# Routing of a mixture-of-experts layer in batches of 10 and 6 token tiles in place of 8 and 8

## What was changed

One constant is changed, and everything that is derived from it follows.

```diff
@@ -56,7 +56,7 @@
     OVER = 14
     SL = BASE + OVER
     FAR = 2048
-    EARLY = 4
+    EARLY = 5
     T1 = 2 * EARLY
```

## The computation

```python
x = x + tanh(g_xattn[0]) * xattn(layernorm(x), ctx_2048, mask)     # x: 32 x 64 x 256
x = x + tanh(g_ffn[0]) * ffn(layernorm(x), router_w, gate_w, up_w, down_w)

def xattn(h, mem, mem_mask):            # mem: 32 x 64 x 256
    scores = where(mem_mask, h @ mem.T * D ** -0.5, -1e30)
    return softmax(scores) @ mem

def ffn(x, router_w, gate_w, up_w, down_w):     # 8 experts, H = 256, I = 512
    route = sigmoid(x @ router_w)
    best, prob = argmax(route, axis=1), max(route, axis=1)
    for e in range(8):
        h = silu(x @ gate_w[e]) * (x @ up_w[e])
        out += where(best == e, h @ down_w[e], 0)
    return out * prob
```

## The kernel as it stood

| what | value |
|---|---|
| median of 3 timed runs | 156.04 us (156.02 to 157.62) |
| time of the profiled execution | 154.44 us |
| its span in the profile | 152.7 us |
| PE (TensorE matmul) busy | 137.4 us, 90% |
| DVE (VectorE) busy | 110.6 us, 72% |
| ACT (ScalarE) busy | 100.2 us, 66% |
| POOL (GpSimd) busy | 77.8 us, 51% |
| `scores` of the last pair on PE | 33.66 to 34.81 us |
| `smallest` of the first batch on DVE, start to start of the next step | 31.89 to 32.49 us |
| list of slots written (`slot_idx`, DVE) | 46.79 us |
| first gather (POOL) | 47.98 us |
| first expert matmul (PE) | 56.47 us |

### One profiled run, no edit

One profiled execution on the slowest core, in us unless ns is written; L12 is line 12 of the kernel. 1 busy time (PEld: TensorE's weight loads), 2 busy tenths in 40 slices (PEclk: granted clock), 3 DMA queues, 4 the chain that ended last, 5 costly groups with the idle time before them and its releaser, 6 DMA issues.

```text
span 152.7 us, 3121 instructions
## 1 busy us (share of the span) xinstructions
PE 137.4 (90%) x1023; PEld 121.8 (80%) x1023; DVE 110.6 (72%) x286; ACT 100.2 (66%) x229; POOL 77.8 (51%) x120
## 2 busy tenths in 40 slices
PE   7978999997968769989999999999999999999830
PEld 2577999995424449969999999999999999999820
DVE  0836999978888953578878787798798788696420
ACT  3527888885599346688598598598588687754100
POOL 7975465801503877801783783774765206107060
PEclk9999999999999999999999999999999999999997
DMA  3896486599991258845557548548537101002020
GB/s 109 264 341 186 140 252 198 168 275 310 300 315 55 74 189 300 272 144 191 184 178 229 178 135 271 170 128 292 185 105 282 38 0 48 9 4 70 6 75 7
DMA packets 21893, 25.48 MB, mean 167 GB/s; under 512 B 2378, under 2 KB 16722, under 8 KB 21872
## 3 DMA queue, kind: packets, MB, share of 16 engines
q1 hardware_dynamic: 19376, 20.99, 42.7%
q0 software_dynamic: 2048, 4.22, 8.6%
q10 hardware_dynamic: 448, 0.02, 0.2%
HBM read 21.27 MB, written 4.47 MB: 169 GB/s over the span
## 4 chain that ended last, share of the span: by engine, by line
PE 62%; issue 8%; DVE 8%; DMA 7%; ACT 6%; SPq 3%; POOL 3%; POOLq 1%; DVEq 0%
PE pf_u L1248 6%; PE pf_u L1250 5%; PE pf_u L1249 5%; PE pf_g L1250 5%; PE pf_g L1248 5%; PE pf_g L1249 5%; DMA xg<-rows_by_token,slot_idx 4%; PE pf_y L1262 4%; PE pf_y L1264 4%; PE pf_y L1263 4%; PE ps_s L1077 4%; PE ps_r L1110 3%; PE pf_y L1273 3%; DMA row<-in_x 3%; PE ps_w L1062 3%
## 5 line engine op out<-in xcount | busy, mean ns | idle before, releaser
L472 POOL DMA_INDIRECT out<-yo,slot_idx x24 | 24.4, 1019 | 39.6 <-DVE yo L962 36.6
L462 POOL DMA_INDIRECT xg<-rows_by_token,slot_idx x24 | 29.4, 1226 | 13.6 <-issue 7.0
L923 DVE TENSOR_TENSOR w_lo<-w_raw,w_hi 128x1024 fp32r<-128x1024 f32 x24 | 28.6, 1218 | 1.3 <-ACT w_hi L617 1.3
L648 ACT ACTIVATE hT_hi<-h 128x288 fp32r<-128x288 f32 x32 | 14.2, 445 | 21.2 <-DVE h L944 20.8
L617 ACT ACTIVATE w_hi<-w_raw 128x1024 fp32r<-128x1024 f32 x24 | 24.3, 1048 | 0.0
L949 DVE TENSOR_TENSOR hT_lo<-h,hT_hi 128x288 fp32r<-128x288 f32 x32 | 14.9, 464 | 10.7 <-ACT hT_hi L648 9.8
L1248 PE MATMUL pf_u<-fxT_hi,w_hi 128*128 128x288 f32 x64 | 19.7, 307 | 0.3 <-DVE w_lo L923 0.3
L1248 PE MATMUL pf_g<-fxT_hi,w_hi 128*128 128x288 f32 x64 | 19.6, 307 | 0.1
L944 DVE TENSOR_TENSOR h<-sl,pf_u 128x288 f32<-128x288 f32 x32 | 14.4, 450 | 6.5 <-ACT sl L643 3.6
L1250 PE MATMUL pf_u<-fxT_lo,w_hi 128*128 128x288 f32 x64 | 18.9, 296 | 0.0
L1250 PE MATMUL pf_g<-fxT_lo,w_hi 128*128 128x288 f32 x64 | 18.9, 296 | 0.0
(11 more groups left out here) (192 smaller groups left out, 327.1 us busy)
## 6 DMA issues: line engine op xcount, KB each, us to landing
w_raw<-in_gate_w SPq DMA_DIRECT2D x8, 512.0 KB, 4.1
w_raw<-in_up_w SPq DMA_DIRECT2D x8, 512.0 KB
w_raw<-in_down_w SPq DMA_DIRECT2D x8, 512.0 KB, 4.5
row<-in_x SPq DMA_DIRECT2D x8, 256.0 KB, 4.0
ctxT<-in_ctx_t SPq DMA_DIRECT2D x16, 128.0 KB, 3.4
ctx_sb<-in_ctx SPq DMA_DIRECT2D x8, 256.0 KB, 3.1
rows_by_token<-row SPq DMA_DIRECT2D x1, 1032.0 KB, 11.3
rows_by_token<-row SPq DMA_DIRECT2D x1, 774.0 KB, 5.8
```

Source lines behind the costliest of these rows:

```text
L462: pool.indirect_dma_start(xg[0:n, e % XR, b, :], None, table, bass.IndirectOffsetOnAxis(ap=slot_idx[0:n, at:at + 1], axis=0), bounds_check ...
L472: pool.indirect_dma_start(out_v, bass.IndirectOffsetOnAxis(ap=slot_idx[0:n, at:at + 1], axis=0), yo[0:n, e % 2, b, :], None, bounds_check= ...
L923: dve.tensor_tensor(w_lo[:, s, m, :], w_raw[:, e % RAW, m, :], w_hi[:, s, m, :].bitcast(F32), ALU.subtract).then_inc(wlo_ready, 1)
```

## On the chip

The edit cost 2.5% of the run time.

The changed kernel takes 161.06 us (median of 10 runs, 159.6 to 162.72) against 157.39 us for the kernel before in the same comparison (155.88 to 158.74); the ratio is 1.0254 with a 95% interval of 1.0202 to 1.0307. The kernel before had a median of 156.04 us in its first three runs; those three are among the ten, and the ratio applied to that level gives 160.0 us, so a good microsecond of the 161.06 is the level of the later runs and not the change. The forecast was 159.3 us with a range up to 160.4.

What follows compares the result with a forecast made beforehand. Latency was taken to bound the kernel up to the slot list, with TensorE filling the expert stage behind it. Second sum 2.6 plus ScalarE 0.9 gave 3.5 us, trimmed to +3.3 for gaps: 159.3 us, range 158.2 to 160.4.

Steps and rivals of the forecast that it cites:

- what the list loses the end loses: Slot list to kernel end: TensorE fills the expert stage, so a delay at the list should reach the end.
- last pair's maximum starts 0.4 us earlier: VectorE, last iteration: without the first batch's scan and one-hot ahead, the maximum starts near 34.85 us, 0.4 earlier.
- running sum ends at 39.0: VectorE: scan, one-hot and running sum now follow the last iteration's mean, so the running sum ends at 39.0 us.
- transposes wait for it and begin near 39.4: TensorE: last pair's transposes stand behind early ranks awaiting the running sum, beginning near 39.4 us instead of 36.47.
- comes at about 40.8, 2.6 us later: VectorE's last second sum: delayed with the transposes, it comes at about 40.8 us, a term of 2.6 us.
- The 0.2 that I had taken off: Transpose to last second sum: some 0.2 of the 1.7 us was waiting for the second exponent.
- ScalarE's larger batch costs 0.9: ScalarE, first batch: ten squares for eight and two longer passes add 0.9 us on the chain to the list.
- some tenths hide in gaps: Whole sum: some tenths of the 3.5 us may be hidden in gaps, so the forecast is +3.3 us.
- running sum might slip in before TensorE needs it: VectorE to TensorE: scan and running sum arrive in time, giving 156.5 us; no chance of its own stated.

Runs made afterwards that it cites:

- TensorE kept busy: Changed kernel plus 14 filler matmuls ahead of the early ranks and 11 fillers for 4 behind the late ranks; 160.76 us against 157.55, ratio 1.0245.

## Looking back

### Why the direction was right and the size was not

The main cause of the loss is that TensorE works in a fixed order and was made to wait at the wrong place. Its ranks of the first batch stand ahead of the last pair's transposes and readout, and they need a running sum that VectorE now finishes at 38.85 us instead of 35.3. TensorE stood for 3.44 us, with transposes behind it whose input had been ready for almost 3 us. With those ranks put behind the last readout, and all else as changed, the slot list came 2.9 us earlier (14.58 for 17.49 us after the start of the last pair's scores). The ratio to the kernel before fell from 1.0254 to 0.9974 (0.9907 to 1.0040), and the median of all runs from 3.7 to 1.1 us above that kernel.

The loss at the slot list, 4.36 us counted from the last pair's scores, splits by the runs as follows.

| part | us | from |
|---|---|---|
| TensorE's wait for the running sum, at full clock | 2.10 | 16.68 with TensorE kept busy, less 14.58 with the ranks behind the readout |
| the clock that falls in that wait | 0.81 | 17.49 as changed, less 16.68 with TensorE kept busy |
| 10 tiles for 8 in the first batch | 0.92 | 14.58 less 13.66 with 8 and 8, ranks behind the readout in both |
| what is left, by the rows the moved steps ahead of the last pair's second sum on VectorE | 0.53 | 13.66 less 13.13 of the kernel before |

The parts depend on the order in which they are taken away. With 8 and 8 tiles the wait is worth 2.07 us (15.73 less 13.66), but the clock 1.71 (17.44 less 15.73); and as long as the clock falls, 10 tiles for 8 cost 0.05 (17.49 less 17.44). The last part agrees with the second sum, which in the kernel with 8 and 8 tiles and the ranks behind the readout starts 0.56 us later than before (5.08 for 4.52), but no run moves those steps.

Point by point:

- That what the list loses the end loses: right. The list came 4.22 us later, the last matmul 4.27.
- That the last pair's maximum starts 0.4 us earlier, and that the running sum ends at 39.0: right. It was 0.5 us and 38.85, of which 0.14 us comes from the scores, which themselves started that much earlier in this execution.
- That the transposes wait for it and begin near 39.4: right, 39.26.
- That the last pair's second sum (the VectorE step that reads TensorE's last readout) then comes at about 40.8, 2.6 us later: this is the step that failed. Its term of the sum was 0.85 us too small. It came at 41.63, 3.45 us later. The way from the transpose to the second sum was taken as 1.7 us of the kernel before, less 0.2 of waiting. It took 2.37. In the 3.4 us in which TensorE was idle its granted clock fell from 1.00 to 0.50, that is from 2.4 to 1.2 GHz, and stayed there until 44.7 us, so that the readout took 2.10 us for 1.13. With 14 filler matmuls in the wait the clock stayed at 1.00, and the same way took 1.70 us. The 0.2 that I had taken off was not to be had either. The Trainium skill, "TensorE: Matmul & The Clock Gate", section "HAM oscillation — how this bites in real kernels", describes this pattern in another kernel: idle time between bursts of matmuls puts the array back to half rate, and the next burst starts cold. The trace agrees, with 2.10 us for 1.13 behind 3.44 us of idleness. The moments of the prediction contained an idle stretch of that length, and what stands behind it was priced at full clock.
- That ScalarE's larger batch costs 0.9: nearly right. With TensorE's clock at 1.00 in this stretch, 10 tiles for 8 moved the list by 0.92 us with the ranks behind the readout and by 0.95 with the wait filled (the second pair differs in seven fillers besides). Of that 0.75 lies behind the second sum in both pairs, and 0.17 and 0.20 ahead of it, where VectorE's moved steps are longer too. But it is not a term that adds up whatever the clock. With the steps late and 8 and 8 tiles the list was no earlier (17.44 us), since at half clock the 20 fillers took 5.95 us for 4.48, held the late ranks back by 1.0 us, and made VectorE's second batch the last to end.
- That some tenths hide in gaps: not far off behind the second sum. The forecast had 0.9 less 0.2 there, and from the second sum to the list the changed kernel lost 0.77 us (9.38 for 8.61). Nothing was hidden ahead of it.
- That the running sum might slip in before TensorE needs it: it did not; TensorE needed it at 35.6 and got it at 39.0.

So at the list the forecast of +3.3 us was short by 0.9 (4.22), and 0.85 of this lies ahead of the second sum: mostly the clock that had fallen, and the 0.2 us of waiting that was taken off. The larger part of the distance in total time is another: 161.06 us lies 1.76 above the forecast of 159.3, and 1.35 of this is the level. The forecast started from 156.04 us, the median of three runs, and the ten runs of the same kernel have a median of 157.39. The ratio applied to the first level would give 160.0, which is inside the range.

What stays open: the parts of 0.8 us and less are read from single profiles, counted from a common moment. Timed runs confirm the loss, and that the ranks' place gives most of it back, but not the rest. With TensorE kept busy in the wait the ratio was 1.0245 (1.0131 to 1.0360), which doesn't resolve 0.8 us.

### What to carry to other kernels

When a step is moved later in one engine's order, look in every other engine's order for what stands behind the wait for it: the price is the delay of ready work there, and it can exceed by far the durations that change. An idle stretch of TensorE that the move creates can cost twice, once as time and once as the clock behind it. Fillers that are there to hold the clock are themselves in the order, and at half clock they ran over here (5.95 us for 4.48). A wait moved off one engine can be waiting on the next: with the ranks out of the way, the moved steps here still stood ahead of the last second sum on VectorE.

### What the runs showed of the hardware

- Equal idle stretches did not do the same to the clock. TensorE waited 1.82 us for ScalarE's rows in the kernel with the ranks behind the readout and in the one with 14 fillers, and did nearly the same before it; in the first the clock stayed at 1.00, in the second it fell to 0.50 from 52.3 to 55.8 us and made three fillers take 1.38 us for 0.81.
- In the changed kernel the clock fell at about 37.9 us, with TensorE idle since 35.6, and stayed at 0.50 to about 44.7, though TensorE worked again from 39.0.
- Much of the difference between the profiles comes from the start and not from the change. In five of the six experiments' profiles the clock fell to 0.50 somewhere between 11 and 19 us, while it stayed at 1.00 there in the profiles of before and after. The last pair's scores started at 35.6 to 36.7 us in those five, and at 33.5 to 34.8 in the other three. Whether the spread of the timed runs (155.88 to 158.74 us for the kernel before) has the same source is not shown. A difference of a microsecond between two single executions of this kernel says nothing; the same difference between two moments counted from a common one in the same stretch does.
- VectorE keeps strictly to its order: the last pair's second sum stood behind the running sum in the kernel with the ranks behind the readout (running sum at 41.69, second sum at 41.93 us) though its readout had started at 40.01, and in the kernel before the second sum started 0.82 us after the start of that readout. The Trainium skill, "Perfetto Trace Analysis", section "Tensor Engine Instruction (MATMUL, LD_WEIGHTS)", says that VectorE and ScalarE are strict queues, unlike TensorE's; for VectorE the trace agrees, with this wait of 1.1 us.
